# Gathered tiles summed in quarters of a zone on TensorE's four column groups

**Profile.** How to read it: one execution, slowest core, us unless ns; L and a number is a source line. 1 busy time by engine, 2 the same in 40 slices (tenths; PEclk the granted TensorE clock), 3 DMA queues, 4 the chain that set the end, 5 groups by cost and what they waited for, 6 DMA issues and landing times.

```text
span 1839.3 us, 34723 instructions
## 1 busy us (share of the span) xinstructions
PE 1659.6 (90%) x11044; PEld 1338.6 (73%) x11044; DVE 1215.0 (66%) x4533; ACT 692.4 (38%) x1736; POOL 1279.2 (70%) x1310
## 2 busy tenths in 40 slices
PE   1499999899966999999999999999999999999998
PEld 1266666688764878888788878788778777777876
DVE  8633333345524777777777777777777777777775
ACT  5644444334411433433333433333333333333343
POOL 1477777777776777777777777777777777777700
PEclk9999999999987999999999999999999999999999
DMA  7666666655584344443444434444344434443410
GB/s 236 207 195 193 184 194 184 189 152 156 154 248 122 110 122 123 122 123 113 123 123 124 123 114 121 124 122 123 114 122 124 122 114 121 123 123 114 122 33 9
DMA packets 144717, 251.15 MB, mean 137 GB/s; under 512 B 28046, under 2 KB 96062, under 8 KB 144542
## 3 DMA queue, kind: packets, MB, share of 16 engines
q0 software_dynamic: 62352, 170.35, 32.4%
q1 hardware_dynamic: 82190, 78.59, 13.2%
HBM read 216.74 MB, written 32.09 MB: 135 GB/s over the span
## 4 chain that ended last, share of the span: by engine, by line
PE 69%; DVE 11%; POOL 7%; issue 5%; ACT 4%; DMA 3%; SPq 0%; POOLq 0%; DVEq 0%; ACTq 0%
PE ps_hidden L877 14%; PE ps_expert L888 14%; POOL sb_ring L618 7%; PE ps_zone L661 6%; PE ps_zone L663 6%; PE ps_proj L815 4%; PE ps_zone L707 4%; PE ps_zone L709 4%; PE ps_turned L672 3%; PE ps_proj L771 2%; PE ps_proj L842 2%; PE ps_hidden L771 2%; PE ps_proj L845 2%; PE ps_turned L867 1%; DMA sb_stage<-keys_values 1%
## 5 line engine op out<-in xcount | busy, mean ns | idle before, releaser
L618 POOL DMA_INDIRECT sb_ring<-xn_table,sb_idx x1299 | 1271.7, 979 | 468.3 <-issue 430.5
L1049 ACT ACTIVATE sb_stage<-ps_hidden,sb_b_col 128x128 f32<-128x128 f32 x784 | 244.8, 363 | 482.3 <-PE ps_hidden L877 479.8
L877 PE MATMUL ps_hidden<-sb_arena 128*128 128x128 f32 x3136 | 424.6, 279 | 0.0
L888 PE MATMUL ps_expert<-sb_arena,sb_stage 128*128 128x256 f32 x1568 | 408.0, 383 | 6.5 <-DVE sb_arena L1542 6.1
L877 PEld LDWEIGHTS ps_hidden<-sb_arena 128*128 128x128 f32 x3136 | 384.4, 192 | 26.7 <-issue 16.6
L661 PE MATMUL ps_zone<-sb_ring,sb_onehot 128*128 128x256 f16 x1299 | 321.3, 277 | 27.2 <-ACT sb_zone_sb L978 15.2
L663 PE MATMUL ps_zone<-sb_ring,sb_onehot 128*128 128x257 f16 x1299 | 322.6, 278 | 0.0
L888 PEld LDWEIGHTS ps_expert<-sb_arena,sb_stage 128*128 128x128 f32 x1568 | 269.5, 192 | 31.0 <-issue 8.7
L1542 DVE SCALAR_TENSOR_TENSOR sb_arena<-ps_expert,sb_small,sb_arena 128x256 f32<-128x256 f32 x392 | 188.5, 481 | 35.7 <-PE ps_expert L888 23.6
L661 PEld LDWEIGHTS ps_zone<-sb_ring,sb_onehot 128*128 128x128 f16 x1299 | 129.3, 100 | 58.2 <-DMA sb_ring<-xn_table,sb_idx 21.1
L663 PEld LDWEIGHTS ps_zone<-sb_ring,sb_onehot 128*128 128x128 f16 x1299 | 128.7, 99 | 43.5 <-issue 1.7
(11 more groups left out here) (175 smaller groups left out, 2131.3 us busy)
## 6 DMA issues: line engine op xcount, KB each, us to landing
sb_ring<-xn_table,sb_idx POOLq DMA_INDIRECT x1299, 2.8
keys_values<-sb_stage SPq DMA_DIRECT2D x49, 256.0 KB, 2.4
sb_stage<-keys_values SPq DMA_DIRECT2D x96, 128.0 KB, 2.8
sb_sums<-x SPq DMA_DIRECT2D x7, 896.0 KB, 11.2
sb_stage<-x SPq DMA_DIRECT2D x49, 128.0 KB
xn_transposed<-sb_stage SPq DMA_DIRECT2D x49, 128.0 KB
sb_arena<-xn_transposed SPq DMA_DIRECT2D x49, 128.0 KB, 3.0
sb_arena<-x SPq DMA_DIRECT2D x49, 128.0 KB, 3.1
```

The lines of the kernel that those rows point to most:

```text
L618: pool.indirect_dma_start(ring3[:, place, 0:2 * D], None, table, bass.IndirectOffsetOnAxis(tile_idx, 0)).then_inc(signal, 16)
L877: mm = pe.matmul(hidden[e % 2][:, j * P:(j + 1) * P], w1_sb[:, e, c, j * P:(j + 1) * P], halves(tokens_t[b % 2])[:, c, :], start=c == 0, s ...
L888: mm = pe.matmul(expert[e % 2][:, 0:D], halves(act_h[e % len(act_h)])[:, c, :], w2_sb[:, e, c, :], start=c == 0, stop=c == KC - 1, skip_gr ...
L1049: ins = act.activation(halves(act_h[e % len(act_h)])[:, j, :], hidden[e % 2][:, j * P:(j + 1) * P], ACT.Gelu, bias=b1_col[:, e * KC + j:e ...
```

**Starting point.**

| what | value |
|---|---|
| median of the runs | 1837.71 us |
| the profiled execution: its time, its span | 1841.72 us, 1839.3 us |
| TensorE matmuls busy | 1659.6 us (90%), 11044 matmuls |
| VectorE busy | 1215.0 us (66%) |
| ScalarE busy | 692.4 us (38%) |
| GpSimd busy | 1279.2 us (70%) |
| mean granted TensorE clock | 0.982 |
| TensorE busy between 800 and 1000 us | 194.58 us |
| GpSimd busy between 800 and 1000 us | 151.60 us |

**Task.**

```python
xn = layernorm(x)
neigh_sum = segment_sum(xn[src], dst)                 # gather by src, add by dst
neigh_mean = neigh_sum / max(deg, 1)
out = relu(concat([xn, neigh_mean]) @ W + b)
x = x + out / norm(out) + linear_attention(xn)        # 8 heads, k softmax over the nodes
t = layernorm(x)
x = x + t + sum over the top 2 of 8 experts of combine_e * (gelu(t @ w1_e + b1_e) @ w2_e + b2_e)
```

**Patch.** A zone's 16 tiles are split in four quarters of four tiles. A quarter's one-hot has 32 columns, counted from the quarter's own first destination, and its sums go to 32 rows of the zone's bank, that is to one of TensorE's four column groups. The tiles of a zone are gathered in an order in which four that follow each other belong to four quarters, and TensorE does four high halves and then four low halves. The bank then holds four stretches with bases of their own; a product with a 128-column one-hot (in place of the transpose) turns them and puts each row at its place in the zone. VectorE makes one-hots for a whole zone at a time and the placing one-hot for each zone; ahead of the first gather it counts destinations from the quarter's base and looks whether any lies outside of the 32 rows. The main loop gets its tiles four at a time, 2.52 a step on average (before 2.6), and the first block's head 17 in place of 16.

```diff
-OH_RING = 16
-OH_BATCH = 4
-LEAD = 8
+QUARTER_TILES, QUARTER_ROWS = 4, 32
+QUARTERS = -(-GATHER_TILES // QUARTER_TILES)
+FAR_OH_RING = 16
+ZONE_LEAD = 2
+OH_ZONES = 4
-HEAD0_TILES = (4, 4, 8)
-MAIN_RATE = 2.6
+HEAD0_TILES = (5, 4, 8)
+MAIN_RATE = 2.52
...
+def tile_at(j):
+    z, place = divmod(j, ZONE_TILES)
+    order = sorted(range(zone_tiles(z)), key=lambda t: (t % QUARTER_TILES, t // QUARTER_TILES))
+    return z, order[place]
...
-    count = [0, 0] + [min(GATHER_TILES - MAIN_TILE, int(MAIN_RATE * k)) for k in range(BLOCKS * EXPERTS - LAG + 1)]
+    count = [0, 0] + [min(GATHER_TILES - MAIN_TILE, int(MAIN_RATE * k / QUARTER_TILES) * QUARTER_TILES)
+                      for k in range(BLOCKS * EXPERTS - LAG + 1)]
...
-                gather(idx[:, DENSE_TILES + j:DENSE_TILES + j + 1], j % RING, landed[j % RING])
+                z, t = tile_at(j)
+                col = DENSE_TILES + z * ZONE_TILES + t
+                gather(idx[:, col:col + 1], j % RING, landed[j % RING])
...
             def sum_tiles(tiles):
+                first = tiles.start
+                while first < tiles.stop:
+                    stop = min(first + QUARTER_TILES, tiles.stop, (first // ZONE_TILES + 1) * ZONE_TILES)
+                    sum_quarters(range(first, stop))
+                    first = stop
+
+            def sum_quarters(tiles):
                 for j in tiles:
...
-                    pe.wait_ge(onehot_made, j // OH_BATCH + 1)
-                    pe.matmul(zone_bank(z)[:, 0:D], oh, rows[:, 0:D], start=first, stop=False, skip_group_check=True)
-                    mm = pe.matmul(zone_bank(z)[:, 0:D + 1], oh, rows[:, D:2 * D + 1], start=False, stop=last,
-                                   skip_group_check=True)
+                for part in (0, 1):
+                    for j in tiles:
+                        z, t = tile_at(j)
+                        c, n = divmod(t, QUARTER_TILES)
+                        oh = quarter_onehot[:, z % OH_ZONES * ZONE_TILES + t, :]
+                        rows, cols = ring3[:, j % RING, part * D:(part + 1) * D + part], D + part
+                        to = zone_bank(z)[c * QUARTER_ROWS:(c + 1) * QUARTER_ROWS, 0:cols]
+                        last = part == 1 and (n == QUARTER_TILES - 1 or t == zone_tiles(z) - 1)
+                        mm = pe.matmul(to, oh, rows, start=n == 0 and part == 0, stop=last, skip_group_check=True)
...
+            def place_rows(sums_sb, to, rows):
+                for k in range(KC):
+                    pe.matmul(turned[:, k * P:(k + 1) * P], sums_sb[0:rows, k * P:(k + 1) * P], to[0:rows, :],
+                              start=True, stop=True, skip_group_check=True)
+                return pe.matmul(turned[:, D:D + 1], to[0:rows, :], sums_sb[0:rows, D:D + 1], start=True, stop=True,
+                                 skip_group_check=True)
...
-                    turn(("zone", z), zone_sb[z % 2]).then_inc(turn_filled, 1)
+                    pe.wait_ge(zone_placed, z + 1)
+                    pe.wait_ge(turn_read, USE["zone", z])
+                    place_rows(zone_sb[z % 2], zone_onehot[z % 2], zone_rows(z)).then_inc(turn_filled, 1)
...
+                for n, (factor, plus) in enumerate(((ALU.mult, -1.0), (ALU.add, P - QUARTER_ROWS))):
+                    dve.wait_ge(dist_made, 5 + n)
+                    for rows, tiles in ((slice(0, P), slice(DENSE_TILES, FULL_TILES)),
+                                        (slice(0, LAST_EDGES), slice(FULL_TILES, FULL_TILES + 1))):
+                        ins = dve.scalar_tensor_tensor(out=dist[rows, tiles], in0=rel_wide[rows, tiles],
+                                                       scalar=float(plus), in1=dist[rows, tiles], op0=factor,
+                                                       op1=ALU.max)
...
-                compare(onehot3[:, place:place + tiles, :], iota16[:, :],
-                        rel_pairs[:, DENSE_TILES + j:DENSE_TILES + j + tiles, :], P).then_inc(onehot_made, 1)
+                compare(quarter_onehot[:, place:place + tiles, :], iota16[:, 0:QUARTER_ROWS],
+                        rel_pairs[:, DENSE_TILES + first:DENSE_TILES + first + tiles, :],
+                        QUARTER_ROWS).then_inc(onehot_made, 1)
...
+            def place_zone_rows(z):
...
+                dve.tensor_scalar(zone_onehot[z % 2][0:rows, :], iota_w[0:rows], place_zone[0:rows, z:z + 1], None,
+                                  ALU.is_equal).then_inc(zone_placed, 1)
...
-                    dve.tensor_tensor(window, turned3, window, ALU.add).then_inc(turn_read, 1)
-                    dve.tensor_copy(zone_deg[:, z:z + 1], zone_sb[z % 2][:, D:D + 1]).then_inc(zone_added, 1)
-                    dve.wait_ge(turn_read, USE["zone", z] + 1)
+                    dve.tensor_copy(zone_deg[:, z:z + 1], turned[:, D:D + 1])
+                    dve.tensor_tensor(window, turned3, window, ALU.add).then_inc(zone_added, 1)
+                    place_zone_rows(z + 2)
+                    dve.wait_ge(zone_added, z + 1)
+                    stand_alone(dve, turn_read)
```

More of the change, by code:

```diff
@@ L78 @@
 LAG = 2
-assert BLOCKS == CHUNK * CHUNKS and DENSE_TILES % DOH_BATCH == 0 and DENSE_TILES % DOH_RING == 0
+assert BLOCKS == CHUNK * CHUNKS and DENSE_TILES % DOH_BATCH == 0
 C_EYE = P
@@ L116, in sum_col, with zone_tiles, zone_rows @@
     return node + ZONE_BACK
+def zone_tiles(z):
+    return min(ZONE_TILES, GATHER_TILES - z * ZONE_TILES)
+def zone_rows(z):
+    return -(-zone_tiles(z) // QUARTER_TILES) * QUARTER_ROWS
+def tile_at(j):
+    z, place = divmod(j, ZONE_TILES)
+    order = sorted(range(zone_tiles(z)), key=lambda t: (t % QUARTER_TILES, t // QUARTER_TILES))
+    return z, order[place]
 def zone_ends(tiles):
@@ L278, in gps_kernel @@
         ring = sb("ring", RING * (2 * D + 1), F16)
-        onehot = sb("onehot", OH_RING * P, F16)
+        onehot = sb("onehot", FAR_OH_RING * P, F16)
         lo_onehot = sb("lo_onehot", DOH_RING * P, F16)
@@ L295, in gps_kernel @@
         place_onehot = [sb("place_onehot0", P), sb("place_onehot1", P)]
+        place_zone = sb("place_zone", ZONES)
+        zone_onehot = [sb("zone_onehot0", P), sb("zone_onehot1", P)]
         zeros = sb("zeros", P + 1)
@@ L306, in gps_kernel @@
         ring3 = ring[:, :].rearrange("p (r c) -> p r c", r=RING)
-        onehot3 = onehot[:, :].rearrange("p (r c) -> p r c", r=OH_RING)
+        onehot3 = onehot[:, :].rearrange("p (r c) -> p r c", r=FAR_OH_RING)
+        quarter_onehot = onehot[:, :].rearrange("p (r c) -> p r c", r=OH_ZONES * ZONE_TILES)
         lo_onehot3 = lo_onehot[:, :].rearrange("p (r c) -> p r c", r=DOH_RING)
@@ L411, in gps_kernel @@
         comb_part = small[:, 208:216]
+        part_col = small[:, 250:251]
+        part_number = small_i[:, 28:29]
         tile_i = small_i[:, 0:GROUP_MOST]
@@ L436, in gps_kernel @@
         set_summed, set_copied, set_added = sem("set_summed"), sem("set_copied"), sem("set_added")
-        placed = sem("placed")
+        placed, zone_placed = sem("placed"), sem("zone_placed")
         zone_copied = sem("zone_copied")
@@ L602, in _ @@
             pool.iota(key_number.bitcast(I32), [[1, KEY_COLS]], base=0, channel_multiplier=0).then_inc(base_made, 1)
+            pool.iota(part_number, [[0, 1]], base=0, channel_multiplier=1)
             pool.iota(row_number.bitcast(I32), [[1, GROUP_SPAN]], base=0, channel_multiplier=0).then_inc(place_row_made, 1)
             pool.wait_ge(place_row_made, 1)
+            pool.tensor_copy(part_col, part_number)
             pool.tensor_copy(row_float, row_number.bitcast(I32)).then_inc(place_row_made, 1)
@@ L650, in sum_tiles @@
             def sum_tiles(tiles):
+                first = tiles.start
[4 more added lines that the diff above has]
+            def sum_quarters(tiles):
                 for j in tiles:
[L652 to L655, removed]
+                    z = j // ZONE_TILES
+                    if j % ZONE_TILES == 0:
                         if z == MAIN_ZONE:
@@ L658, in sum_tiles @@
                         wait(pe, zone_copied, z if z < MAIN_ZONE else z - 1)
+                        pe.wait_ge(onehot_made, z + 1)
                     pe.wait_ge(landed[j % RING], (j // RING + 1) * 16)
-                    pe.wait_ge(onehot_made, j // OH_BATCH + 1)
-                    pe.matmul(zone_bank(z)[:, 0:D], oh, rows[:, 0:D], start=first, stop=False, skip_group_check=True)
-                    mm = pe.matmul(zone_bank(z)[:, 0:D + 1], oh, rows[:, D:2 * D + 1], start=False, stop=last,
-                                   skip_group_check=True)
-                    if j in GROUP_LASTS:
-                        mm.then_inc(groups_used, 1)
+                for part in (0, 1):
[7 more added lines that the diff above has]
+                        mm = pe.matmul(to, oh, rows, start=n == 0 and part == 0, stop=last, skip_group_check=True)
+                        if part == 1 and j in GROUP_LASTS:
+                            mm.then_inc(groups_used, 1)
             def turn(use, ins):
```

(62 more changed lines are left out.)

**Effect.** Change in run time: -1.7%.

The changed kernel takes 1804.43 us (median of four runs, 1801.69 to 1807.17) against 1837.96 us before (four runs): ratio 0.9826, 95% interval 0.9814 to 0.9838. It is faster by 1.7%.

A forecast was written before the change was run, and what follows sets the result against it. The prediction took GpSimd's gathers as the only bound: last gather at 1,736 us, plus 4 to land and be summed, plus 50 for the remaining work, gives 1,790 us, range 1,768 to 1,828.

The forecast's parts named there:

- That the column groups run together: In the gathered tiles' sums on TensorE: four column groups work in parallel, taking over 100 us off about 0.29 ms of matmuls.
- Gathers stay, and become the only bound. TensorE then waits for them: In the long expert stage: 1,299 gathers alone keep GpSimd occupied from 66.9 to 1,750.7 us, and TensorE waits for them.
- The last gather near 1,736 us: End of GpSimd's gathers: put near 1,736 us, where the kernel before had them occupy GpSimd until 1,750.7 us.
- a few microseconds: Ahead of the first gather: added VectorE passes cost a few microseconds.
- some 10 us of gain: Between gathers: GpSimd gains its own waits, some 10 us in all.
- 5 to 10 us: In GpSimd's gathers: perhaps 5 to 10 us gained from gathers that run longer than 0.95 us.
- A tail of 54 us after the last gather: After the last gather: 4 us to land and be summed, plus 50, with last tiles summed in step 375, not 363.
- Over 100 us of TensorE's time goes: In the gathered tiles' matmuls, about 0.29 ms over all tiles: over 100 us goes should the four column groups run together.
- the placing gives back some: On TensorE: the placement product gives back some of the over 100 us saved; no size given.
- The slower rival: In some 325 batches: groups do not overlap, two waits each to empty the array, about 100 us, some 1,900 us; slower 0.18.

**Why the prediction was right on the whole, and where it was wrong.**

The forecast was 1,790 us, with a range of 1,768 to 1,828; 1804.4 us lies in it, and the direction was right. The gain forecast was 48 us, the measured one 33.5 us.

The main cause of the outcome: the change moves twelve of the main loop's 392 steps from behind the last gathered sum to before it, and makes TensorE fast enough to bear that. In the profiled executions the work after the last sum falls from 81.7 to 54.4 us, by 27.3 us, and the last sum comes 6.6 us earlier (1757.6 to 1751.0 us); these make up the 33.9 us between the two executions. The 6.6 us match what was won ahead of the main loop, where the first block's router product comes at 581.6 us in place of 587.8. Neither half of the change does it alone (the two middle rows were timed beside the kernel before at 1838.38 us):

| kernel | time, us | last gather | last sum | last sum to end |
|---|---|---|---|---|
| before (old sums, 2.6 a step) | 1837.96 | 1750.7 | 1757.6 | 81.7 |
| old sums, 2.52 a step | 1825.91 | 1753.3 | 1770.1 | 51.8 |
| new sums, 2.6 a step | 1829.85 | 1738.7 | 1746.3 | 81.1 |
| after (new sums, 2.52 a step) | 1804.43 | 1745.3 | 1751.0 | 54.4 |

With the new pace alone the tail is as short, but TensorE comes late to it: last sum 12.5 us later than before. With the new sums alone TensorE waits 37.4 us for gathers (between 600 and 1740 us), the main loop takes as long as before, and the tail stays long. Together they give more (1.7%) than their sum (0.6% and 0.4%).

Point by point.

- **That the column groups run together: right.** With the tiles reordered so that a batch stays in one group, eight matmuls took 0.98 us in place of 0.33 and the kernel 1950.8 us. The Trainium skill ("TensorEngine Tiling (Array Packing)", Key Properties) states that different tiles can execute their matmuls in parallel; the trace agrees, at about three times the speed and not four. About 0.1 us goes on either side of a batch, whether its groups overlap or not. The same section of the Trainium skill states that changing the tiling mode drains the engine; the 0.1 us fits that, but no run here parts a drain from other causes.
- **"Gathers stay, and become the only bound. TensorE then waits for them": wrong.** This is the step that failed. In the changed kernel TensorE waits for gathers only 3.1 us between 600 and 1740 us, and with a fifth of the gathers left out the time falls only 5.6 us by the medians, to 1798.8 (some 9 us by the ratios to the kernel before). That GpSimd issues almost without a gap says that it is hardly held up, not that it holds anybody up: the ring lets it be up to 24 tiles ahead. At 2.6 tiles a step a block needs 20.8 gathers, at 1.255 us each 26.1 us; at 2.52 it needs 20.2, 25.3 us. The blocks of the changed kernel take 25.0 us on average (1150.5 us from the first block's router product to that of block 46, 46 blocks later). As an estimate from these figures, the lead shrinks by some 11 gathers over the loop at 2.52, which the ring of 24 can bear; at 2.6 and the same blocks it would be some 40, more than the ring holds, and there TensorE does wait, 37.4 us. That the wrong bound still gave an end of the gathers only 9 us off is in part luck: at 2.52 tiles a step the gathers and the blocks have nearly the same pace, so either of them puts the end at about the same place.
- **The last gather near 1,736 us: 9 us too early.** The first gather came 6.1 us later, where "a few microseconds" had been allowed, and less came back between the gathers: the pauses that are clearly longer than the usual 0.30 us fell from 17.7 to 10.0 us in all (some 10 us of gain had been put down), and what gathers take beyond the usual 0.946 us fell from 45 to 41 us (5 to 10 us had been put down), both added up over the timeline.
- **A tail of 54 us after the last gather: it took 60.1.** The mechanism, that the last tile is summed in step 375 in place of step 363, was right, and 5.7 us passed between the last gather's start and the last sum's where I had put 4. The other 4 us came after it (54.4 us where 50 had been put). The last zone now ends in the last step of a block, and TensorE's transpose of the next tokens waits 1.85 us until VectorE has added it (DVEq L248 below is VectorE's signal for that); behind that wait the granted clock is 0.57 between 1758 and 1766 us, the lower of its two levels (1.2 GHz) for most of it. The two steps behind it take 6.5 us (1759.48 to 1765.97); the same two took 3.8 us in the kernel before, at a granted clock of 1.00. TensorE in order of time there:

```profile
1753.13 0.71 PE L719 MATMUL ps_turned<-sb_zone_onehot,sb_zone_sb 32*128 32x128 f32 x4
...
1757.73 0.41 PE L713 MATMUL ps_turned<-sb_consts,sb_arena 128*128 128x128 f32 x2 [1.85 <-DVEq L248]
1758.61 1.02 PE L905 MATMUL ps_turned<-sb_router,sb_arena 128*128 128x8 f32 x4 [0.47 <-ACT sb_arena L1094]
1759.48 2.05 PE L926 MATMUL ps_hidden<-sb_arena 128*128 128x128 f32 x8
1761.33 1.91 PE L937 MATMUL ps_expert<-sb_arena,sb_stage 128*128 128x256 f32 x4
```

- **"Over 100 us of TensorE's time goes", the placing gives back some: about right, but little of it became time.** A batch of four tiles costs 0.53 us with its way in and out, where it cost 0.9: some 325 batches save about 120 us, an estimate from these figures. Placing a zone takes 0.58 us where turning it took 0.22, so 82 zones give back some 30. TensorE's busy time fell by 69 us in all (1659.6 to 1590.4), and the time by 33.5. In the main loop, as TensorE does its part sooner, it waits for others instead. Its longest waits between 600 and 1740 us, first in the kernel with the old sums and the new pace, then in the changed kernel:

```profile
PE ps_turned L672 <- DVE sb_sums L1374: 10.4, 6, 1.7
PE ps_turned L672 <- ACT sb_stage L1039: 4.0, 7, 0.6
PE ps_expert L888 <- DVE sb_arena L1542: 3.9, 15, 0.4
```

```profile
PE ps_turned L713 <- DVEq L248: 15.8, 12, 1.9
PE ps_expert L937 <- DVE sb_arena L1628: 9.9, 22, 0.9
PE ps_turned L905 <- ACT sb_arena L1094: 8.5, 18, 0.5
PE ps_proj L891 <- ACT sb_stage L1090: 6.7, 14, 0.5
PE ps_turned L719 <- ACT sb_stage L1090: 4.5, 8, 0.6
```

  Most of these are hand-overs between TensorE, ScalarE and VectorE in the head of a block or at the end of a zone; at L937 an expert's product waits until VectorE has taken up the one before. With half of the sums' matmuls taken out of the kernel that already lacked a fifth of the gathers, 4 us were won in the main loop, of some 23 that TensorE was freed of there (estimated from batches of 0.23 us in place of 0.33), and 11 us ahead of it. In the main loop TensorE's waits between 600 and 1740 us rose from 49.2 to 72.5 us in all. So the sums still count in the stages before the main loop, while in it most of what TensorE is freed of turns into waits for VectorE and ScalarE. That the hand-overs set the pace there is argued from this; no run made one of them shorter.

- **The slower rival, no overlap and two emptyings a batch, some 1,900 us:** did not come to pass, because the groups overlap; with the four tiles of each batch put into one group the kernel took 1950.8 us (one run).

**What to carry to other kernels.**

An engine that issues without a gap need not be the bound: with a ring between, look whether its consumer waits for it, or take some of its work away and see whether the time moves. Where work is spread over a loop, the work left after its last piece is part of the price, and the spreading rate belongs to the pace of producer and consumer; here a faster consumer was worth little until the rate was set anew, and the new rate little until the consumer was faster. Rates other than 2.6 and 2.52 were not tried. Narrow matmuls that follow each other gain from column groups only if neighbours lie in different groups, and each change between narrow and whole-array shapes takes its toll, so batch them (about 0.1 us on each side here).

**What the runs showed of the hardware.**

- Eight matmuls with 128x32 weights and 256 columns took 0.33 us when they took turns among four column groups and 0.98 us when all eight lay in one group; as 128x128 matmuls they took 0.9 us. In one group the narrow matmuls were no faster than wide ones.
- Around each such batch the neighbouring whole-array work was about 0.1 us longer on either side (0.96 in place of 0.87 us before it, 1.16 in place of 1.05 us after it). The kernel before shows the same 1.16 us behind a pair of matmuls with 8 rows (at 904.21 us).
- Between 600 and 1765 us the changed kernel has nine waits of 1.85 to 1.92 us in an otherwise busy TensorE. The mean granted clock of the 8 us from the end of the wait was 0.57 behind one of them, 0.79 behind four and 1.00 behind the other four. In the kernel before it was 0.79 behind three of nine waits of 1.73 us and 1.00 behind six. What parts them was not tried.
